# One f32 product of C with the carried state in place of three fp32r passes

## The edit

C is loaded as it is, in one transfer, and not split. Sp_hi, Sp_lo and the two operations that make them go, and psYo is one f32 product of C and S, which waits for S (`s_ok`).

```diff
-        CT = hi_lo("CT_e", [P, L])
+        CT = sb("CT_e", [P, L])
...
-        Sp = hi_lo("Sp", [P, GH * HD])
...
-                    for q in range(NQ):
-                        sp.dma_start(ct_stage[q], v["ct_dram"][b][:, q * TQ:(q + 1) * TQ]).then_inc(ct_in[q], 16)
...
+                    sp.dma_start(CT[:, :], v["ct_dram"][b]).then_inc(rest_in, 16)
...
-                    for q in range(NQ):
-                        act.wait_ge(ct_in[q], 16)
-                        nc.scalar.copy(CT[hi][:, q * TQ:(q + 1) * TQ], ct_stage[q]).then_inc(ct_hi, 1)
...
-                    for q in range(NQ):
-                        dve.wait_ge(ct_hi, q + 1)
-                        nc.vector.tensor_tensor(CT[lo][:, q * TQ:(q + 1) * TQ], ct_stage[q], CT[hi][:, q * TQ:(q + 1) * TQ], ALU.subtract).then_inc(xn_lo, 1)
...
-                if chunk(n) < NC - 1:
-                    need(pool, sh_ok, n_st(G, n))
-                    need(pool, yo_mm, n_yo(G, n))
-                    nc.gpsimd.tensor_tensor(Sp[lo][:, :], flat(S[(n + 1) % 2]), Sp[hi][:, :], ALU.subtract).then_inc(sl_ok, 1)
...
-            def state_high(G, n):
-
-                if chunk(n) < NC - 1:
-                    need(act, s_ok, n_st(G, n))
-                    need(act, yo_mm, n_yo(G, n))
-                    nc.scalar.copy(Sp[hi][:, :], flat(S[(n + 1) % 2])).then_inc(sh_ok, 1)
...
-                need(pe, sl_ok, n_st(G, n - 1))
+                need(pe, s_ok, n_st(G, n - 1))
                 need(pe, v_ok, at(G, n))
-                for i, (c, p) in enumerate(PASSES):
-                    mm = nc.tensor.matmul(flat(psYo), CT[c][:, chunk(n) * P:chunk(n) * P + P], Sp[p][:, :], start=(i == 0), stop=(i == 2))
-                mm.then_inc(yo_mm, 1)
+                nc.tensor.matmul(flat(psYo), CT[:, chunk(n) * P:chunk(n) * P + P], flat(S[n % 2]), start=True, stop=True).then_inc(yo_mm, 1)
```

More of the change, by code:

```diff
@@ L969, in change @@
     stage = [a.rearrange("p (k t) -> p k t", k=KT) for a in (flat(xs[0]), flat(xs[1]), flat(zs[0]), flat(zs[1]))]
-    ct_stage = [flat(a) for a in v["S"] + v["xt"]]
     res = [dec[q // 2][:, q % 2, :, :].rearrange("p h l -> p (h l)").rearrange("p (c d) -> p c d", d=HID) for q in range(NQ)]
@@ L976, in change @@
         ve, rt, r0, r1 = (cx.enter_context(nc.sbuf_tensor(f"f_{n}{b}", [P, NC], F32)) for n in ("ve", "rt", "r0", "r1"))
-        r_in, xn_in, ct_in = ([s(f"{n}{q}") for q in range(NQ)] for n in ("r_in", "xn_in", "ct_in"))
+        r_in, xn_in = ([s(f"{n}{q}") for q in range(NQ)] for n in ("r_in", "xn_in"))
         w_in = [s(f"w0_in{i}") for i in range(len(halves))]
-        g0_in, w_hi, w_lo, ct_hi, xn_hi, xn_lo, f_chain, f_sqrt, f_done, cleared = (s(n) for n in (
-            "g0_in", "w_hi", "w_lo", "ct_hi", "xn_hi", "xn_lo", "f_chain", "f_sqrt", "f_done", "cleared"))
+        g0_in, w_hi, w_lo, xn_hi, xn_lo, f_chain, f_sqrt, f_done, cleared = (s(n) for n in (
+            "g0_in", "w_hi", "w_lo", "xn_hi", "xn_lo", "f_chain", "f_sqrt", "f_done", "cleared"))
         with nc.Block() as block:
@@ L1082, in scan @@
 def scan(nc, sem, v, sq):
-    (ident, ssq, xn, CT, Btok, CBT, acc, wx, wz, wo, wst, gr, segR, segL, cacc, xs, zs, dec, xt, xdt, xdec, S, Sp, Sd, y, yT, junk, flat,
+    (ident, ssq, xn, CT, Btok, CBT, acc, wx, wz, wo, wst, gr, segR, segL, cacc, xs, zs, dec, xt, xdt, xdec, S, Sd, y, yT, junk, flat,
      psX, psZ, psT, psSO, psSeg, psYo, psYd, STEPS, TURNS, SEGS, HH, TU, CREDIT, OUT_DONE) = (v[n] for n in (
-         "ident ssq xn CT Btok CBT acc wx wz wo wst gr segR segL cacc xs zs dec xt xdt xdec S Sp Sd y yT junk flat "
+         "ident ssq xn CT Btok CBT acc wx wz wo wst gr segR segL cacc xs zs dec xt xdt xdec S Sd y yT junk flat "
          "psX psZ psT psSO psSeg psYo psYd STEPS TURNS SEGS HH TU CREDIT OUT_DONE").split())
@@ L1094, in scan @@
         "x_mm", "z_mm", "seg_mm", "xt_mm", "yo_mm", "yd_mm", "st_mm", "yt_mm", "op_mm")]
-    tap0, x_ok, z_ok, exp_ok, xt_ok, yth_ok, sq_ok, wh_ok, sh_ok = act_sems = [s(n) for n in (
-        "tap0", "x_ok", "z_ok", "exp_ok", "xt_ok", "yth_ok", "sq_ok", "wh_ok", "sh_ok")]
+    tap0, x_ok, z_ok, exp_ok, xt_ok, yth_ok, sq_ok, wh_ok = act_sems = [s(n) for n in (
+        "tap0", "x_ok", "z_ok", "exp_ok", "xt_ok", "yth_ok", "sq_ok", "wh_ok")]
     tap, conv, xdt_ok, m_ok, u_ok, v_ok, s_ok, acc_ok, ytl_ok, wol_ok = dve_sems = [s(n) for n in (
         "tap", "conv", "xdt_ok", "m_ok", "u_ok", "v_ok", "s_ok", "acc_ok", "ytl_ok", "wol_ok")]
-    xdec_ok, sd_ok, sl_ok, xD_ok, v2_ok, yf_ok, wl_ok = pool_sems = [s(n) for n in ("xdec_ok", "sd_ok", "sl_ok", "xD_ok", "v2_ok", "yf_ok", "wl_ok")]
+    xdec_ok, sd_ok, xD_ok, v2_ok, yf_ok, wl_ok = pool_sems = [s(n) for n in ("xdec_ok", "sd_ok", "xD_ok", "v2_ok", "yf_ok", "wl_ok")]
     acc_zero = s("acc_zero")
@@ L1364, in step @@
                     silu_z(G, n + 2)
-                state_high(G, n)
                 if chunk(n) == 0:
@@ L1495, in _ @@
             dve.wait_ge(acc_zero, 1)
-            dve.wait_ge(rest_in, 32 * (sq + 1))
+            dve.wait_ge(rest_in, 48 * (sq + 1))
             for j in range(2):
@@ L1639, in _ @@
             decay(0, SG, 0)
-            pe.wait_ge(rest_in, 32 * (sq + 1))
+            pe.wait_ge(rest_in, 48 * (sq + 1))
             with pe.Fori(0, TURNS) as G:
```

## The computation

```python
x = hidden
xn = _layernorm(x)
x = x + _L0_attn_ref(xn, ...) + _L0_ffn_ref(xn, ...)
# in _L0_attn_ref: 64 heads of 64 channels, state size 128
Y_diag = einsum('bcln,bcsn,bhcls,bcshp->bclhp', Cc, Bc, Lmat, xdt)
states = einsum('bcln,bhcl,bclhp->bchpn', Bc, decay_states, xdt)
new_states = einsum('bhzc,bchpn->bzhpn', decay_chunk, states)
Y_off = einsum('bcln,bchpn,bhcl->bclhp', Cc, new_states[:, :-1], exp(A_cs))
y = Y_diag + Y_off + x * D
y = rmsnorm(y * silu(z)) * norm_weight
return y @ W_out
```

## The kernel as it stood

| | before |
|---|---|
| median of the runs | 3016.75 us |
| the profiled execution: its time | 3018.5 us |
| its span | 3016.4 us |
| VectorE (DVE) busy | 2543.7 us, 84% |
| TensorE (PE) busy | 2491.7 us, 83% |
| GpSimd (POOL) busy | 2267.5 us, 75% |
| ScalarE (ACT) busy | 1926.8 us, 64% |
| VectorE busy between 440 and 1600 us | 1008.93 of 1160 us |
| mean granted TensorE clock | 0.938 |

### Profiler output for the unedited kernel

The page is one execution under the profiler, slowest core; times in us unless marked ns, Lnnn a source line. Parts: engine busy times, 40 slices in busy tenths (PEclk is TensorE's granted clock), DMA queues, the critical chain, the costliest instruction groups (busy, mean ns, idle before and its releaser), DMA issues. The chain is left out here.

```text
span 3016.4 us, 66865 instructions
## 1 busy us (share of the span) xinstructions
PE 2491.7 (83%) x22269; PEld 2008.0 (67%) x22269; DVE 2543.7 (84%) x4155; ACT 1926.8 (64%) x3436; POOL 2267.5 (75%) x1724
## 2 busy tenths in 40 slices
PE   4408554999999989998999759999999899989997
PEld 3407543777777777777777647777777777777775
DVE  7797315999898989998999869998999899989997
ACT  2301215777677777777777667776777777777775
POOL 3292764888788878887888748887888788878886
PEclk9757786999999999999999979999999999999998
DMA  5401586000000000000000030000000000000001
GB/s 193 183 7 51 142 174 161 20 14 17 15 17 14 17 15 17 14 17 15 11 21 16 29 139 17 14 17 15 17 15 17 15 17 14 17 15 18 14 17 58
DMA packets 99177, 122.35 MB, mean 41 GB/s; under 512 B 13318, under 2 KB 75440, under 8 KB 98224
## 3 DMA queue, kind: packets, MB, share of 16 engines
q1 hardware_dynamic: 82764, 95.51, 10.0%
q0 software_dynamic: 10256, 13.11, 2.6%
q10 hardware_dynamic: 5780, 9.02, 1.0%
HBM read 83.38 MB, written 42.61 MB: 42 GB/s over the span
## 5 line engine op out<-in xcount | busy, mean ns | idle before, releaser
L1424 DVE TENSOR_TENSOR dec<-dec,CBT_e 128x512 f32<-128x512 f32 x516 | 681.2, 1320 | 9.1 <-ACT dec L1313 9.1
L1411 DVE SCALAR_TENSOR_TENSOR conv<-psX,gr,conv 128x256 f32<-128x256 f32 x1560 | 637.0, 476 | 51.1 <-ACT conv L1296 32.3
L1215 POOL TENSOR_TENSOR xdec<-xdt,gr 128x512 f32<-128x512 f32 x258 | 274.7, 1065 | 451.5 <-DVE xdt L1418 438.1
L1313 ACT ACTIVATE dec<-psSeg 128x512 f32<-128x512 f32 x520 | 312.3, 601 | 187.7 <-PE psSeg L1544 182.3
L1233 POOL TENSOR_TENSOR Sp_lo<-S,Sp_hi 128x512 fp32r<-128x512 f32 x240 | 405.3, 1689 | 11.6 <-ACT Sp_hi L1339 11.6
L1219 POOL TENSOR_TENSOR xt<-xt,gr 128x512 f32<-128x512 f32 x258 | 376.8, 1461 | 0.0
L1229 POOL TENSOR_TENSOR y<-y,xt 128x512 f32<-128x512 f32 x256 | 340.6, 1330 | 0.0
L1236 POOL TENSOR_TENSOR y<-y,zs 128x512 f32<-128x512 f32 x256 | 335.4, 1310 | 1.3
L1573 PEld LDWEIGHTS psYd<-xdt,dec 128*64 128x64 f32 x8192 | 264.3, 140 | 75.0 <-issue 75.0
L1608 PE MATMUL psSO<-wo_hi,yT_lo 128*128 128x256 f32 x1032 | 190.8, 307 | 140.0 <-DVE yT_lo L1459 140.0
L1573 PE MATMUL psYd<-xdt,dec 128*64 128x64 f32 x8192 | 300.0, 227 | 0.0
(11 more groups left out here) (255 smaller groups left out, 6473.3 us busy)
## 6 DMA issues: line engine op xcount, KB each, us to landing
wgu<-in_L_ffn_w_gate_up SPq DMA_DIRECT2D x32, 256.0 KB, 3.3
wst<-in_L_attn_W_in ACTq DMA_DIRECT2D x16, 512.0 KB, 3.7
wst<-in_L_attn_W_out SPq DMA_DIRECT2D x16, 512.0 KB, 4.1
wst<-in_L_attn_W_in SPq DMA_DIRECT2D x16, 512.0 KB, 3.6
gr<-grp_dram SPq DMA_DIRECT2D x18, 272.0 KB, 2.8
grp_dram<-grp SPq DMA_DIRECT2D x1, 4352.0 KB, 14.8
odd_dram<-zrow SPq DMA_DIRECT2D x1, 4224.0 KB, 26.9
segL<-acs_dram SPq DMA_DIRECT2D x264, 12.0 KB
```

The lines of the kernel that those rows point to most:

```text
L1215: nc.gpsimd.tensor_tensor(xdec[n % 2][:, :, :], xdt[n % 2][:, :, :], per_head(n, 2), ALU.mult).then_inc(xdec_ok, 1)
L1313: nc.scalar.activation(dec[(n // SG) % 2][:, n % SG, HH * j:HH * j + HH, :], psSeg[:, :, :], ACT.Exp).then_inc(exp_ok, 1)
L1411: nc.vector.scalar_tensor_tensor(cacc[q % 2][:, j, :], x_bank(G, q, j)[:, k:k + SEG], const(q, j, k), cacc[q % 2][:, j, :], ALU.mult, ALU. ...
L1424: nc.vector.tensor_tensor(d, d, CBT[:, chunk(n), :].unsqueeze(1).to_broadcast([P, HH, P]), ALU.mult).then_inc(m_ok, 1)
```

## A guess before measuring

VectorE was taken to bound the 256 scan steps, but for a short wait for TensorE; gains of 19, 8, 6 and 8 us, together 41 us off 3016.75, gave about 2976 us; predicted 2977 us, range 2952 to 2998 us.

## Timing with the edit

Run time went down by 1.6%.

The kernel after took 2966.01 us (median of 4 runs, 2962.61 to 2970.90), the kernel before, beside it, 3016.14 us: a ratio of 0.9835, with a 95% interval of 0.9816 to 0.9854, so 50 us less (44 to 56 by the interval). The predicted 2977 us was 11 us too slow; the range held the time.

The account below looks back on a forecast made before the run.

Parts of the forecast that it names:

- the waits for ScalarE: In the scan, ScalarE's shorter step should end VectorE's small waits for the first tap: 6 us.
- the removed work: In the scan, GpSimd's subtraction, 1.69 us a step, and ScalarE's cast: neither worth its own duration, the product hardly waits.
- the xdt product: VectorE operation in each of 256 steps: loses the 0.07 us mean excess that late GpSimd work causes, 19 us.
- wo_lo would lose 8 us: VectorE operations of 1.20 us overlapping the same GpSimd work: estimated gain 0.12 us each, 64 times, 8 us.
- the long dec products: VectorE operations in the scan: keep colliding with GpSimd operations that start from xdt, so given no gain.
- the f32 product: TensorE in each step: at most 0.1 us more, within the time it now waits for VectorE.
- the loads and splits of C: Start of each of two sequences: four casts and four subtractions of C go, 4 us each, 8 us.
- the other way that was feared: f32 product costs TensorE 0.2 us a step, passed on: adds 51 us, 3027 us; chance of slower by over 0.2%: 0.06.

## Looking back

### Why the prediction was right, and which term was too small

Direction and mechanism were right; one term, the waits for ScalarE, was too small by half. The kernel runs 256 steps, one for each of 16 chunks in each of 16 groups (eight in each of the two sequences). The main cause of the 50 us is that a subtraction went from GpSimd's list, and with it an overlap that had stretched two kinds of VectorE operations: xdt (x times its step size) and wo_lo (the low part of the output weights). VectorE sets the time of a step, with 0.83 us in which it waits for TensorE's output product: the plain step took 9.18 us before and after, though GpSimd lost 1.7 us in it. With the subtraction alone put back, the kernel took 3001.1 us, 13.5 us below the kernel before where the changed one is 50.1 us below; so it accounts for about 37 us. With it put back in nine of the fifteen chunks that had it, the kernel took 2970.4 us, 44.2 us below the kernel before; of the 5.9 us that are missing, 4.2 come from one chunk, in which it again stretched an xdt product. In the other eight its load cost nothing that the steps show: only its lateness at certain operations does. ScalarE's cast of the state, alone put back, cost 14 us, which overlap with the 37 in one chunk by 5 us, and the starts of the sequences, where C is no longer split, about 6 us.

- That VectorE works through a step but for a wait for TensorE, and the removed work is worth none of its own duration, as it sits on engines with slack: right. GpSimd lost 320 us and ScalarE 103 us; the span lost 49.6 us.
- That the xdt product, stretched from 0.68 to 1.06 us where a GpSimd operation still ran, would lose its excess, 19 us: right. Its busy time fell by 21.2 us, to a mean of 0.681 us. (The prediction's own row gives 0.759 less 0.68 us, in 256 steps 20 us.) The excess was not a small part of every step: it was 0.37 us in 57 of the 258 xdt products, and nothing in the others. It ended 0.54 to 0.55 us after the GpSimd operation that it had met, in the kernel before and with the subtraction put back. The Trainium skill, "SBUF — State Buffer", section "Who interferes with whom", says that a VectorE instruction with two inputs in SBUF and a GpSimd instruction that reads SBUF exclude each other, and that the one that starts second waits for the first to finish. The traces agree, as xdt has both inputs in SBUF and took up to 1.07 us, while the conv operations just ahead of it, with one input in PSUM, kept about 0.48 us each with GpSimd at work beside them.
- That wo_lo would lose 8 us: right, 8.0 us (1.197 to 1.073 us, 64 times); the 0.12 us for each was an estimate.
- That the long dec products would keep their collisions: right, 1.320 and 1.321 us on average. They meet GpSimd operations that start from the xdt product, so both move together.
- That the f32 product costs TensorE at most 0.1 us a step, inside time in which it waits for VectorE: right. It takes 1.02 us against 0.95 us for the three passes, and TensorE's wait for yT_lo fell from 0.65 to 0.48 us (medians of a step). With the subtraction and the cast put back and the f32 product kept, the steps of chunks 1 to 15, by their medians, were within 0.03 us of the kernel before. So the other way that was feared, 0.2 us a step passed on, did not come.
- That the loads and splits of C at the start of the two sequences are worth 8 us: near. From the first cast of the start to the first xdt product it was 36.3 us before and 32.3 after in the first sequence, and 35.2 and 33.0 us in the second: 6.3 us. This is read from the traces; no run put the splits of C back alone.
- That ScalarE's shorter step ends VectorE's waits for the first tap, which ScalarE makes, worth 6 us: this is the term that was too small. With the cast of the state alone put back, the kernel took 2978.7 us, 35.8 us below the kernel before; the cast is worth 14 us. The prediction had priced it by the idle time in the profile. That names 0.28 us for each wait, but the step lost 0.37 to 0.40 us, in the steps of chunks 4 and 10 of all 16 groups: 32 times 0.39 us is 12.5 us. The idle time leaves out that VectorE operations overlap by about 0.1 us when they follow on each other, and do not behind a wait: six conv operations in a row take 2.44 us, and broken by the wait 0.48, 0.27 and 2.05, in all 2.80 us.

The terms do not add up freely. Chunk 4 was 0.39 us slow in the kernel before by the wait for ScalarE; with only the cast gone it would have been slow by the xdt overlap, as the run with the subtraction alone put back shows (9.52 us against 9.18 us). Its 6 us needed both removals. From the steps, the gain is 0.37 us in chunks 1, 3, 11 and 12 (24 us), 0.39 us in chunks 4 and 10 (12.5 us), 0.25 us in 8 and 9 (8 us), less 0.08 us in chunk 15 (1.3 us): 43 us, of 43.5 us measured over the scans.

### What to carry to other kernels

Where VectorE bounds a loop and GpSimd works beside it, look at the shortest and the longest duration of each VectorE operation, not only its mean: those that come in two lengths show where another engine's lateness counts, and their excess, times their number, is a first price of what relief of that engine is worth. Here it was 29 us, and the run measured about 37: the price leaves out the collisions that come up once another wait is gone. Split the loop into its steps by the spacing of one operation; a gain that lies in a few kinds of steps is missed by averages, and a wait that repeats is better priced by the step's extra length than by its idle time.
When two removals guard the same step, price the step once, and ask what the second delay does when the first is gone.

### What the runs showed of the hardware

The extra time of xdt is set by when the GpSimd operation ends, not by its size: overlaps of 0.42 to 0.52 us cost 0.28 to 0.39 us, each time with an end 0.54 to 0.55 us behind that of the GpSimd operation, in all 201 stretched xdt products of four runs. Overlaps of 0.11 to 0.12 us cost nothing (chunk 4 of the kernel before, 16 times). The other engine pays as well: the subtraction took 1.72 us beside a dec product (`dec<-dec,CBT_e`, both inputs in SBUF) and 1.26 us at its shortest.

With the subtraction gone, the operation that came to stand in its place, the product with the gate zs, took over its delay. GpSimd's `y<-y,zs` went from 1.31 to 1.57 us on average; the page of the kernel after has

```profile
L1223 POOL TENSOR_TENSOR y<-y,zs 128x512 f32<-128x512 f32 x256 | 401.2, 1567 | 20.1
```

so of the 405.3 us that the subtraction had shown in the kernel before, GpSimd gave 66 us back here.
